# Openings of three stages placed inside the stage ahead, layer norms one group early, and the copies of segment attention's transposed exponentials all on ScalarE

### Which function is being tuned?

```python
x = x + attn_a(ln(x))   # softmax((x Wq^T + bq)(x Wk^T + bk)^T / 32) + eye, less its row mean, times x
x = x + ffn(ln(x))      # xr, xk: mu * x + (1 - mu) * x_prev (row above); sigmoid(xr Wr^T) * (relu(xk Wk^T)^2 Wv^T)
x = x + attn_b(ln(x))   # infini-attention: 4 segments of 512 rows, 8 heads of 128, causal softmax in the segment,
                        # plus a memory M, z carried from segment to segment, gated by sigmoid(beta)
x = x + ffn(ln(x))      # the same weights as the first ffn
```

### Which lines change?

The opening of the first ffn (layer norm, transposes, copies, mixing of group 0) moves into the last row tiles of `attn_a`; that of `attn_b` (transposes of segment 0) into the last group of the first ffn; that of the second ffn into the last segment of `attn_b`. Inside an ffn the normalized rows of a group are made at the end of the group two ahead, and its transposes stand in the middle and at the end of the preceding `kmm`. The normalized rows of the first ffn's groups 0 and 1 lie in the weight slot of `wv1`, whose load is now gated by their transposes. k units run four heads ahead, not two. In the last group of the first ffn all `rmm` come ahead of the `vmm`. Both copies of a head's exponentials are ScalarE's.

Shared helpers:

```diff
-    out = [("T", 0, c, 0) for c in range(4)]
-    out += [("k", 0, 0, 0), ("k", 0, 1, 0), ("q", 0, 0, 0), ("q", 0, 1, 0)]
+    t = [("T", 0, c, 0, 6 + c % 2) for c in range(4)]
+    out = [("k", 0, h, 0) for h in range(4)] + [("q", 0, h, 0) for h in range(2)]
     out += [("v", 0, t, 0) for t in range(4)]
-    return [u + (3 + i % 5,) for i, u in enumerate(out)]
+    return t + [u + (3 + (i + 3) % 5,) for i, u in enumerate(out)]
...
-    t = [("T", G + 1, h, 0, 2)] if G + 1 < NSEGS and h < 4 else []
+    t = [("T", G + 1, h, 0, 2)] if h < 4 else []
     v = [("v", (n + 4) // H, n % 4, (n + 4) % H // 4, 7)] if n + 4 < H * NSEGS else []
-    if n + 2 < H * NSEGS:
-        return t, v, [("k", (n + 2) // H, (n + 2) % H, 0, 7)], [("q", (n + 2) // H, (n + 2) % H, 0, 7)]
-    return t, v, [], []
+    k = [("k", (n + 4) // H, (n + 4) % H, 0, 7)] if n + 4 < H * NSEGS else []
+    q = [("q", (n + 2) // H, (n + 2) % H, 0, 7)] if n + 2 < H * NSEGS else []
+    return t, v, k, q
...
+    eseg = sb("eseg", [P, 1280], BF16)
...
-    Ebuf = ebuf.ap()[:, 0, 0:1280]
+    Ebuf = eseg.ap()
+    xk0 = xnt[:, 4096:8192].rearrange("p (c s) -> p c s", c=NC)
...
+        elif name == "wv1":
+            eng.wait_ge(e_fmT.sem, e_fmT.n(b, 1, 3))
...
+    def ln_tile(b, f, g, t):
+        if f == 0 and g < 2:
+            return warena[:, SLOT["wv1", b], 4 * g + t, :]
+        return xn_tm[:, t, :]
+    def front_at(f, g):
+        return (1, 3) if f == 0 and g == 0 else (3, 7)
+    def fm_bank(f, g, half):
+        return (5 if f == 0 and g == 1 else 6) + half % 2
+    def xk_of(f, g):
+        return xk0 if f == 1 and g == 0 else xrxk[:, 1, :, :]
+    def muxk_of(f, g):
+        return relu_b if f == 1 and g == 0 else mux[:, 1, :, :]
```

GpSimd, order of the loads and inverse deviations:

```diff
         for b in range(BL):
             loads(b, ("wq0", "wk0", "A"))
-            ln_rstd(b, 0)
-            loads(b, ("wr1", "wv1"))
+            for g in range(4):
+                ln_rstd(b, 0, g)
+            loads(b, ("wr1",))
             residual(b)
+            ln_rstd(b, 1, 0)
+            ln_rstd(b, 1, 1)
             loads(b, ("wk1",))
-            ln_rstd(b, 1)
-            loads(b, ("wkb", "wqb"))
-            ln_rstd(b, 2)
+            loads(b, ("wv1",))
+            ln_rstd(b, 1, 2)
+            ln_rstd(b, 1, 3)
+            ln_rstd(b, 2, 0)
+            ln_rstd(b, 2, 1)
+            loads(b, ("wkb",))
```

TensorE (`front` and `turn_segment` hold the transposes, as before):

```diff
+                if g + 1 < NG:
+                    front(g + 1, halves)
+                elif f == 0:
+                    if halves[0] == 0:
+                        fm_ready(b, 3)
+                    for half in halves:
+                        if half >= 2:
+                            units_evacuated(b, U_BEFORE[OPENING[half]])
+                        turn_segment(b, OPENING[half])
...
-                                             for dc in range(NC)]).then_inc(e_fkT.sem, 1)
+                                          xk_of(f, g)[:, dc, :]) for dc in range(NC)]).then_inc(e_fkT.sem, 1)
+                    if ec == front_at(f, g)[0]:
+                        ahead(g, (0, 1))
+                    if ec == front_at(f, g)[1]:
+                        ahead(g, (2, 3))
...
                     pe.wait_ge(e_mx.sem, e_mx.n(b, f, g, 1, 3))
+                if f == 0 and g == 0 and t == 0:
+                    pe.wait_ge(e_pvE.sem, e_pvE.n(b, NT - 1, 1))
+                if f == 0 and g == 0 and t == 1:
...
-            if f == 0:
-                pe.wait_ge(e_pvE.sem, e_pvE.n(b, NT - 1, 1))
-            else:
-                pe.wait_ge(e_acc.sem, e_acc.n(b, NSEGS - 1, H - 1))
-            front(0)
             for g in range(NG):
                 kmm(g)
-                if g + 1 < NG:
-                    front(g + 1)
                 rmm(g, 0)
                 rmm(g, 1)
-                vmm(g, 0)
-                rmm(g, 2)
-                vmm(g, 1)
-                rmm(g, 3)
+                if f == 0 and g == NG - 1:
+                    rmm(g, 2)
+                    rmm(g, 3)
+                    vmm(g, 0)
+                    vmm(g, 1)
+                else:
+                    vmm(g, 0)
+                    rmm(g, 2)
+                    vmm(g, 1)
...
+                if t in (12, 13):
+                    pe.wait_ge(e_ptD.sem, e_ptD.n(b, t - 1))
+                    pe.wait_ge(e_ptA.sem, e_ptA.n(b, t - 1))
+                    pe.wait_ge(e_apA.sem, e_apA.n(b, 1, 1))
+                    pe.wait_ge(e_apD.sem, e_apD.n(b, 1, 1))
+                    for half in (2 * (t - 12), 2 * (t - 12) + 1):
+                        fm_half(b, 0, half, half % 2, [ln_tile(b, 0, 0, i) for i in range(4)])
...
-            for u in OPENING:
+            for u in OPENING[4:]:
+                if u[:3] == ("k", 0, 2):
+                    pe.wait_ge(e_fvE.sem, e_fvE.n(b, 0, NT - 1, 1))
                 unit(u)
-                if u[:3] == ("q", 0, 0):
+                if u[:3] == ("q", 0, 1):
+                    pe.wait_ge(e_fkE.sem, e_fkE.n(b, 0, NG - 1, NC - 1))
                     scores(0, 0)
```

VectorE, end of `attn_a` and the heads of `attn_b` (`evac` and `front` in the ffn move in the same way):

```diff
+                if t in (10, 13):
+                    front(t // 13)
+                if t in (12, 13):
+                    fm_evac(b, 0, 0, 2 * (t - 12), 0)
+            first_column(0)
+            mix_k(0, 0)
+            mix_k(0, 1)
             copy_turned(NT - 1)
+            mix_k(0, 2)
+            mix_k(0, 3)
             finish(NT - 2)
             finish(NT - 1)
         def attn_b(b):
...
                         finish(Gp, hp)
-                    dve.wait_ge(e_tT.sem, e_tT.n(b, G, h, 0))
-                    dve.tensor_copy(ptbuf[:, 0:8, :], pbb[0][:, 0:1024]).then_inc(e_tD.sem, 1)
                     for u in t + v:
...
-                    if G + 2 < NSEGS and h == 5:
-                        apply_segment(G + 2)
+                    if G + 2 <= NSEGS and h == 5:
+                        apply_segment(b, G + 2)
+                    if G == NSEGS - 1 and h == 4:
+                        first_column(0)
+                    if G == NSEGS - 1 and h == 5:
+                        front(1)
+                    if G == NSEGS - 1 and h >= 5:
+                        mix_k(0, h - 5)
                     if G > 0 and 2 <= h <= 5:
                         dve.wait_ge(e_xb.sem, e_xb.n(b, G - 1, H - 1))
                         bn_tile(b, 3, 4 * (G - 1) + h - 2)
+            mix_k(0, 3)
             finish(NSEGS - 1, H - 1)
-            dve.wait_ge(e_xb.sem, e_xb.n(b, NSEGS - 1, H - 1))
-            for lc in range(4):
-                bn_tile(b, 3, 4 * (NSEGS - 1) + lc)
         dve.wait_ge(e_sm.sem, 16)
```

ScalarE, the ffn and the heads of `attn_b`:

```diff
-                if more:
-                    evac(g + 1)
+                for ec in range(NC):
+                    relu(g, ec)
+                    if g == 0:
+                        scaled(0, 1, (ec,))
+                    if ec == front_at(f, g)[0]:
+                        evac(g + 1, 1)
+                    if ec == front_at(f, g)[1]:
...
+                if g + 2 < NG or (g + 2 == NG and f == 0):
+                    front(g + 2)
...
+                    act.copy(ptbuf[:, 0:8, :], pbb[0][:, 0:1024]).then_inc(e_tD.sem, 1)
                     act.wait_ge(e_tT.sem, e_tT.n(b, G, h, 1))
                     if G < NSEGS - 1:
...
-                    if G + 2 < NSEGS and h == 5:
-                        apply_segment(G + 2)
+                    if G + 2 <= NSEGS and h == 5:
+                        apply_segment(b, G + 2)
+                    if G == NSEGS - 1 and h >= 4:
+                        scaled(0, 0, (2 * h - 8, 2 * h - 7))
```

More of the change, by code:

```diff
@@ L245, in slot_gate @@
             eng.wait_ge(e_as.sem, 16)
-        elif name in ("wr1", "wv1") and b == 0:
+        elif name == "wv1":
+            eng.wait_ge(e_fmT.sem, e_fmT.n(b, 1, 3))
+        elif name == "wr1" and b == 0:
             eng.wait_ge(e_pre.sem, 1)
@@ L324, in gpsimd_program, with ln_rstd @@
         gp.memset(xn_fm[:], 0.0).then_inc(e_pool.sem, 1)
[L326 to L334, removed]
+        def ln_rstd(b, L, g):
+            sl = slice(4 * g, 4 * g + 4)
+            gp.wait_ge(e_bn.sem, e_bn.n(b, L, 4 * g + 3))
+            gp.tensor_scalar(out=stats[:, sl, 4:5], in0=stats[:, sl, 3:4], scalar1=LN_EPS, scalar2=None,
+                             op0=ALU.add).then_inc(e_vpe.sem, 1)
+            gp.wait_ge(e_vpe.sem, e_vpe.n(b, L, g))
+            gp.tensor_tensor(out=stats[:, sl, 5:6], in0=stats[:, sl, 4:5], in1=mhalf[:].unsqueeze(2),
+                             op=ALU.pow).then_inc(e_rstd.sem, 1)
         def add_heads(b, G, h):
@@ L389, in mm_row, with fm_half @@
             return last
[L391 to L402, removed]
+        def fm_half(b, k, half, bank, src):
+            for dci in range(2):
+                dc = 2 * half + dci
+                for t in range(4):
+                    op = pe.transpose(pbb[bank][:, 512 * dci + 128 * t:512 * dci + 128 * t + 128],
+                                      src[t][:, 128 * dc:128 * dc + 128], identb[:])
+            op.then_inc(e_fmT.sem, 1)
         def fm_ready(b, k):
```

(208 more changed lines are left out.)

140 lines of the change are left out of this document (64 added, 76 removed).

### What does the profiler show before the change?

How to read it: one execution, slowest core, us unless ns; L and a number is a source line. 1 busy time by engine, 2 the same in 40 slices (tenths; PEclk the granted TensorE clock), 3 DMA queues, 4 the chain that set the end, 5 groups by cost and what they waited for, 6 DMA issues and landing times.

```text
span 4358.3 us, 67900 instructions; the slowest of 8 cores (4343.6 to 4358.3 us)
## 1 busy us (share of the span) xinstructions
PE 3787.2 (87%) x23297; PEld 1940.8 (45%) x23297; DVE 2474.1 (57%) x4980; ACT 1734.7 (40%) x2715; POOL 783.9 (18%) x821
## 2 busy tenths in 40 slices
PE   3998988869899898886989989888697998978879
PEld 2444445534444444453444444455344444445434
DVE  4234657865533465785643347588563335668855
ACT  1222535544322353544522245354442224445443
POOL 3400011230330001123033000222204100022310
PEclk9999999989899999998989999999898999999989
DMA  6101040032500104003240100300433010120121
GB/s 152 28 1 20 1 59 1 1 59 78 136 1 6 15 1 59 1 1 59 97 117 1 20 1 1 59 1 2 87 107 78 1 20 1 20 40 1 22 57 59
DMA packets 65596, 160.12 MB, mean 37 GB/s; under 512 B 7280, under 2 KB 7280, under 8 KB 65264
## 3 DMA queue, kind: packets, MB, share of 16 engines
q0 software_dynamic: 45696, 86.00, 12.8%
q1 hardware_dynamic: 19568, 69.77, 4.5%
HBM read 199.79 MB, written 35.65 MB: 54 GB/s over the span
## 4 chain that ended last, share of the span: by engine, by line
PE 72%; DVE 11%; issue 7%; DMA 4%; ACT 3%; POOL 2%; DVEq 0%; SPq 0%; ACTq 0%; POOLq 0%
PE psA L388 26%; PE acc L388 25%; PE psB L388 13%; DVE bst L780 3%; DVE a L1050 3%; PE psA L671 1%; PE psA L590 1%; DMA warena<-wvb 1%; POOL warena L270 1%; DMA x_tm<-x 1%; ACT a L1223 1%; PE acc L736 1%; DMA bvb_s<-bvb 1%; ACT a L1333 1%; DMA out<-x_tm 1%
## 5 line engine op out<-in xcount | busy, mean ns | idle before, releaser
L388 PE MATMUL psA<-a,warena 128*128 128x512 bf16 x3072 | 695.7, 386 | 66.0 <-DVE a L840 62.0
L388 PEld LDWEIGHTS psA<-a,warena 128*128 128x128 bf16 x3072 | 303.7, 99 | 442.4 <-issue 94.9
L388 PE MATMUL psB<-xn_fm,warena 128*128 128x512 bf16 x1952 | 463.7, 380 | 15.7 <-ACT a L1333 6.4
L388 PE MATMUL acc<-a,xn_fm 128*128 128x512 bf16 x2048 | 452.5, 379 | 2.2 <-ACT xn_fm L1279 2.2
L388 PE MATMUL acc<-warena,a 128*128 128x512 bf16 x1792 | 402.4, 379 | 0.0
L1333 ACT ACTIVATE a<-psB,smalls_s 128x512 bf16<-128x512 f32 x244 | 167.8, 688 | 543.2 <-PE psB L388 538.0
L780 DVE BATCH_NORM_STATS2 bst<-x_tm 128x6 f32<-128x512 f32 x512 | 326.6, 680 | 83.1 <-DMA bvb_s<-bvb 38.9
L1223 ACT ACTIVATE a<-xn_fm,smalls_s 128x512 bf16<-128x512 bf16 x512 | 319.1, 710 | 0.7
L388 PEld LDWEIGHTS acc<-a,xn_fm 128*128 128x128 bf16 x2048 | 197.6, 98 | 229.0 <-issue 2.4
L388 PE MATMUL acc<-warena,ebuf 128*128 128x512 bf16 x1280 | 291.9, 379 | 0.0
L966 DVE TENSOR_REDUCE mrow<-acc 128x1 f32<-128x2048 f32 x64 | 146.6, 2291 | 235.8 <-PE acc L388 235.8
(11 more groups left out here) (178 smaller groups left out, 5871.5 us busy)
## 6 DMA issues: line engine op xcount, KB each, us to landing
out<-x_tm SPq DMA_DIRECT2D x64, 512.0 KB, 2.7
x_tm<-x SPq DMA_DIRECT2D x48, 512.0 KB, 4.1
warena<-wrT POOLq DMA_DIRECT2D x64, 256.0 KB, 9.1
warena<-wvfT POOLq DMA_DIRECT2D x64, 256.0 KB, 17.5
warena<-wkfT POOLq DMA_DIRECT2D x64, 256.0 KB, 9.0
x_tm<-x SPq DMA_DIRECT2D x4, 2048.0 KB, 26.1
warena<-wkb POOLq DMA_DIRECT2D x32, 256.0 KB, 9.4
warena<-wqb POOLq DMA_DIRECT2D x32, 256.0 KB, 9.1
```

What stands on the lines that cost most here:

```text
L388: last = pe.matmul(out, l, r, start=(k == 0), stop=(k == len(pairs) - 1))
```

### How long did it take before?

| what | value |
|---|---|
| profiled execution's own time | 4359.94 us |
| span of the cores in it | 4343.6 to 4358.3 us (page: core 4, 4358.3 us) |
| TensorE busy | 3787.2 us (87%) |
| VectorE / ScalarE / GpSimd busy | 2474.1 (57%) / 1734.7 (40%) / 783.9 us (18%) |
| mean granted TensorE clock, by core | 0.957 to 0.961 |
| chain that ended last, by engine | PE 72%, DVE 11%, issue 7%, DMA 4%, ACT 3%, POOL 2% |
| weight loads, queue of GpSimd | 256 KB pieces, 8 to a weight; median from issue to landing 9.0 us (wkfT) to 17.5 us (wvfT) |
| VectorE's copy into `ptbuf` in attn_a | 64 copies of 128x1024, 691 ns each |

### What was predicted before the run?

TensorE (87% busy) was taken to bound the kernel, standing still at the stage openings. Gains of 211 + 25 + 28 + 24 less 52 us give 236 us, from 4358 to about 4120 us; 8 in 10 between 4050 and 4235 us.

### What happened to the run time?

The kernel now needs 3.8% less time.

The changed kernel took 4185 to 4199 us, where the kernel before took 4357 to 4360 us: ratio 0.9615, 95% interval 0.9575 to 0.9656. In some executions of either kernel the cores of one die, or of both, run at a lower clock and take several per cent longer; such cores and the times of such executions are left out here and in all that follows. The profiled execution took 4188.28 us, its slowest core (5) 4186.7 us; mean granted clock 0.971 to 0.974, from 0.957 to 0.961.

The account below looks back on a forecast made before the run.

Parts of the forecast that it names:

- The openings' waits: In the ffn openings, TensorE's waits on the layer norm's rows (100.8 us) and first mix (63.5 us) would go.
- 25 us of waits of the transposes: Inside the ffn, the transposes' waits on their copies, 32.2 us, would mostly go, say 25 us.
- 24 us from the clock: In the 8 ffn openings the lowered clock would be recovered, some 3 us each, 24 us.
- a late weight load: The first ffn's value weight now loads inside its first group: a loss of 4 us per entry, 16 us in all.
- runs beside matmuls of the stage ahead: The openings' same work would run beside matmuls of the preceding stage, removing 210.7 us of waits.
- Segment attention was to gain 38 us: Gains of 46.4 us of row waits and 28 us from the copy, less 4 and 5 us per entry given back.
- 7.6 us forecast: Segment attention's opening, per entry: its share of 46.4 us of row waits gone, less 4 us for the late value weight.
- The copy's 28 us: Before a head's scores, half of 56.1 us of waits on VectorE's copy would go, as ScalarE does three copies in a row.
- The price of the work that moved into the last heads: Mixing burdens VectorE in segment attention's last heads, which have little TensorE work: a loss of 5 us per entry.
- The way in which the time was to end slower: Three late weight loads per entry (210 us) and ScalarE's added copy in 128 heads (128 us): about 4460 us; slower, chance 0.02.

### Why was the prediction right in direction and too large?

The main cause of the measured gain of some 171 us: the two ffn openings no longer stand alone between the stages. Over the four entries the first ffn fell from 786.8 to 707.9 us and the second from 837.5 to 719.0 us, 197 us together, of which 27 us were lost elsewhere on balance. From the end of segment attention to the second ffn's first key matmul 31.0 us passed per entry before and 2.2 us after; with this one opening put back alone it was 22.7 us, and the kernel took 4239 to 4241 us instead of 4185 to 4199 us. The first ffn's opening was not put back alone; there the 18 us between the first attention's last matmul and the first key matmul are gone from every entry of the trace.

Point by point, the forecast being a gain of 236 us (to 4120 us, range 4050 to 4235 us):

- The ffn stages. The openings' waits (100.8 and 63.5 us), 25 us of waits of the transposes, 24 us from the clock, less 16 us for a late weight load, were put at 197 us together; measured were 197 us. That the sum meets so closely is in part luck, since its parts are off both ways. The two openings account for about 188 us (18.2 us in the first ffn and 28.8 us in the second, four times each). TensorE's gaps of over 0.3 us in the two stages (mean of cores 0, 2, 4 and 5) fell by 168 us in sum, where the forecast had 189 us of waits: inside the groups new waits of 11.7 and 9.7 us stand where 32.2 us stood, because VectorE comes late with a copy and a mix. The other 29 us are matmul time: about 8 us of it the second ffn's 32 transposes per entry, which moved out and which the forecast did not count, and about 20 us the clock (estimates from the traces). The late load that was charged 16 us (the first ffn's value weight) made TensorE wait 0.4 us.
- The first attention. Here the forecast failed most: it took the work that moved there as free ("runs beside matmuls of the stage ahead"). The stage became 38.8 us longer over the four entries. Of that, 20.2 us are VectorE's order: the last half of the mix stood ahead of the evacuation that TensorE's last matmuls wait for, a wait of 4.41 us instead of 1.56 us, and a granted clock of 0.50 (1.2 GHz) over the 4.6 us behind it; with the evacuation put first the kernel took 4164.72 us. Another 10.3 us were lost once, in the first entry: a weight load had left GpSimd's program, so its pass over x began 4.6 us earlier and blocked VectorE's row tiles, one of which took 16.1 us instead of 0.8 us; with GpSimd's pass held the kernel took 4177.38 us. The two edits were not run together. The rest, about 8 us if their gains add up, is near what the 32 transposes per entry should cost that moved in (16 of them took 1.06 us in the changed kernel: an estimate of 2.1 us per entry); that they are the rest is not shown.
- Segment attention was to gain 38 us and gained 12 us. The opening did what was forecast, a gain of 8.6 us per entry up to the second head (7.6 us forecast): the waits on the normalized rows went, and the load of the v weight, which starts only with the first ffn's last matmul, now ends it; with ScalarE's evacuations put ahead of its other work the wait on that weight grew from 10.1 to 27.6 us and the first v projection came no earlier. The copy's 28 us were nearly right only as a whole, and not for the reason given: with the copy back on VectorE the kernel took 4207 to 4212 us, 20 us more (by stage 16 us in segment attention and 10 us in the second ffn), but in the kernel before the same move alone gained at most some 7 us, since 56.3 us of waits on ScalarE took the place of 56.1 us on VectorE. Most of its worth arises beside the mix and the layer norm that moved to VectorE. The price of the work that moved into the last heads was put at 20 us and is 31 us, seen when the second opening was put back alone. ScalarE has a share in it: it normalizes two row tiles (2.36 us) ahead of the copies that the next head's scores wait for, and they wait 5.0 us.
- The clock rose, but not at all the places that the forecast counted. The second ffn's first 30 us in the first entry were granted 0.89 where the opening had 0.53, but the 35 us ahead of it, the last heads, only 0.79, where before they had 0.92: TensorE is busy for 20.07 us of them instead of 25.03 us, and its first 32 key matmuls still took 9.42 us where 32 later ones took 7.07 us.
- The way in which the time was to end slower (three late weight loads at 17.5 us each, and 1 us of copying in every head) did not come: of the loads TensorE waited 10.1 us in all for one and 0.4 us for another.

By stage (the ffns, segment attention, the first attention): forecast 197 + 38 + 0 us, measured 197.4 + 12.1 - 38.8 us, 171 us. The time lay inside the range, 65 to 79 us above the forecast. The step that failed most is the work taken as free in the first attention: put at nothing, it cost 38.8 us. The second is the sizing of segment attention, where the moved work cost 31 us instead of 20 us and the copy gave 16 us of its 28 us.

### What carries over to other kernels?

An opening moved into the stage ahead is gained in full only if each engine's program there has the moved work behind what the old stage still waits for: look, for every engine that gets new work, at which wait of the bottleneck its next old operation ends. Summed waits with a releaser's name say little on what undoing a move costs; the stage lengths say it, and so does undoing it. A move can be worth little alone and 20 us beside another one that loads the same engine.

### What did the runs show of the hardware?

One VectorE operation of 0.8 us (float32 rows scaled and shifted to bf16, SBUF to SBUF) took 16.1 us, on all eight cores, while GpSimd ran 13 operations on other rows of the same float32 tensor for 15.33 us. VectorE's is recorded from 0.25 us ahead of GpSimd's first (core 5), and yet it did not end between any two of them. GpSimd's run ended because its next operation needed the very rows that VectorE was on, so how long the block could have lasted is not shown. VectorE's operation took 0.8 us again when GpSimd began behind it. In the run that held GpSimd's pass back, GpSimd ran for 17.66 us beside VectorE's copies out of PSUM, and TensorE's wait on them was 2.77 us as in the kernel before.

The Trainium skill, page "SBUF — State Buffer", section "Who interferes with whom", says that VectorE in a 2-port mode and GpSimd exclude each other at a shared port pair, the second to come blocked until the first is done. The trace agrees that one blocks fully, with 16.1 us, but the block lasted through a run of 13 instructions and not through one; in which mode VectorE's operation ran, no run here shows.
